# Second GAT layer: low halves of the projection issued one tile ahead, row maxima spread between the weight's splits, targets in groups of 4, 3 and 3

## The chip, the core and the metric

The kernel runs on one core of one Trainium2 chip. The metric is the device time of one execution in microseconds (us). TensorE is called PE in the profile, VectorE DVE, ScalarE ACT, GpSimd POOL and SyncE SP.

## The reference, cut to what matters

A graph of 1250 nodes and 20000 edges goes through a two-layer graph attention network (GAT) and then a relational convolution with 34 relations. The change lies in the second GAT layer, which has one head of 768 channels:

```
h1 = relu(gat_layer(h, W1, ..., heads=8, out_ch=128))        # 1250 x 1024
h  = h1 @ W2.T                                               # 1250 x 768, the second projection
e  = leaky_relu(a_src[src] + a_dst[dst], 0.2)                # one score for each edge
ex = exp(e - segment_max(e, dst)[dst])
out = segment_sum(ex / segment_sum(ex)[dst] * h[src], dst)   # the second attention
x  = x + out + b2;  h = relu(layernorm(x))                   # input of the relational part
```

The relational part takes the mean of the source rows for each pair (target, relation) and multiplies it by that relation's 768x768 weight.

## The kernel before

Nodes are padded to NT = 10 tiles of 128. The graph is held as a dense 1280 x 1280 matrix of edge counts, `CT`. Matrix products that need float32 accuracy are made of three products of rounded halves: high by high, high by low, low by high. ScalarE writes the rounded high half, and VectorE writes the low half as a difference. The kernel is a sequence of blocks. In each block every engine has its own program, and a block's end is a barrier for all five engines.

**The block of the second projection (lines 999 to 1238).** TensorE first makes prefix sums and the scores' products, then turns the weight W2 in KH = 8 slices of 768 columns (`turn`). For each slice ScalarE writes `w2hi` and VectorE `w2lo` (line 1108); `turn(k)` waits for the low half of slice k - 2, because two places in PSUM are used in turn. VectorE then writes the low half of node tile 0 (`low(0)`, line 1113), ten row maxima over masked scores (line 1119, one for each tile, 1280 columns read from PSUM) and eight small operations on 10 columns, the last of which signals `s_M2`. ScalarE's `high(1)` waits for `s_M2`, because its output lies over the mask.

For each node tile j TensorE does 48 matmuls (line 1224: 8 slices x 3 products x two widths, 512 and 256). It waits for `low(j)` before them. Behind them it does `sources(j - 1)`, 40 small matmuls (line 1212) on one-hot tables for four relations. This builds the table of source nodes for each (node, relation) pair. VectorE makes the tables in `one_hots(j)` (lines 1138, 1142, 1145) and takes the products in `sources(j)` (line 1154): four reductions, each written at an offset that `value_load` reads from SBUF into a register. The order on VectorE is

```
one_hots(0)
for j in range(1, NT):
    low(j)
    sources(j - 1)     # waits for TensorE's sources(j - 1), which stands behind its projection of tile j
    one_hots(j)
```

There are 34 relations, so `one_hots` has work for j = 0 to 8, and for two relations alone at j = 8. ScalarE copies a finished tile out of PSUM and then writes `high(j + 2)`.

GpSimd runs the first 80 of 176 indirect gathers of slot numbers in this block (line 178); the other 96 run in the next block. SyncE's program is: load W2; store the slot table; wait for `rows2`, which ScalarE writes after tile 1 (the shifted maxima, turned by TensorE behind tile 1's products); store them and read them back twice as rows; then a loop of 95 rounds (line 1023) that fills the unused tiles of `msg_dram` with finite numbers. The first 68 rounds only add to a semaphore. The last 27 issue two transfers of 384 KB each.

**The block of the second attention (lines 1240 to 1443).** The targets are handled in batches, `BATCH = ((0, 4), (4, 4), (8, 2))`: four, four and two target tiles. A unit is one batch with one tile of sources k, so there are 30 units. In each unit VectorE writes `larger(n)`, ScalarE its exponential, VectorE `weigh(n)` (times the counts), ScalarE `high(n)` and VectorE `low(n)`, on 128 columns for each target tile. TensorE then does six matmuls for each target tile (line 1442). `take_batch` scales a batch's sums out of PSUM into `x2`. It stands on VectorE behind `low` of the second unit of the next batch, and TensorE's first unit of that batch waits for each tile that it overwrites. The layer norm of a batch's tiles (`measure`, `root`, `norm`, `rows_out`) is spread over the next batch's units, one tile a unit from the third on. For the last batch it follows after the end. SyncE stores each row tile to `h_dram`, from which the relational part starts.

Of the kernel before, what the change touches and what calls it, by code (L numbers as in the profile page):

```python
# [16 lines left out]
NEGATIVE = -1e30  # L17
BIG = 3e38

NT = -(-NODES // P)  # L20
LAST = NODES - (NT - 1) * P
NP = NT * P
KD = DIM // P
HID = HEADS * HEAD_DIM
KH = HID // P
# [5 lines left out]
REL_TILES = (EDGES - RELATIONS) // P + 1 + RELATIONS  # L31
# [19 lines left out]
def gnn_kernel(nc, x, src, dst, etype, W1, as1, ad1, b1, W2, as2, ad2, b2,  # L51
# [3 lines left out]
    ALU, ACT, AX = mybir.AluOpType, mybir.ActivationFunctionType, mybir.AxisListType  # L55
    ds = bass.ds
# [23 lines left out]
    with top:  # L80
# [19 lines left out]
        def banks(b, n):  # L100

            return PSf[:, b * 512:b * 512 + n]
# [13 lines left out]
        rtab = keep("rtab", [P, REL_ROOM])  # L116
# [3 lines left out]
        rel_base = keep("rel_base", [1, RELATIONS], i32)  # L120
# [140 lines left out]
        mask = region_p[:, 0:UPPER].bitcast(bf16).rearrange("p (j s) -> p j s", s=NP)  # L261
# [688 lines left out]
        RQ = 4  # L950
# [5 lines left out]
        with ExitStack() as st:  # L956
# [7 lines left out]
            unused2 = region_h[:, REST:REST + NP]  # L964
# [4 lines left out]
            M2 = sb("M2", [P, NT])  # L969
# [26 lines left out]
            s_uv2d, s_uv2r, s_uv2b, s_uv2t, s_uv2, s_M2 = (sem(n) for n in (  # L996
                "uv2_products", "uv2_row", "u2_spread", "uv2_turned", "uv2_ready", "second_maxima"))

            with nc.Block() as block:
# [54 lines left out]
                def _(dve):  # L1054
                    v = nc.vector
# [47 lines left out]
                    link(v.scalar_tensor_tensor(first[:, :], trel[:, :], 1.0, first[:, :], ALU.add, ALU.mult))  # L1103
                    v.tensor_copy(next_rel[:, :], first[:, :]).then_inc(s_runs, 1)

                    for k in range(KH):
                        dve.wait_ge(s_w2h, k + 1)
                        v.tensor_tensor(w2lo[:, k, :], banks(2 * (k % 2), DIM), w2hi[:, k, :].bitcast(f32),
                                        ALU.subtract).then_inc(s_w2l, 1)

                    def low(j):
                        dve.wait_ge(s_h1h, j + 1)
                        v.tensor_tensor(h1lo[j % 2][:, :, :], hA[:, j, :, 0:HEAD_DIM], h1hi[j % 2][:, :, :].bitcast(f32),  # L1113
                                        ALU.subtract).then_inc(s_h1l, 1)

                    low(0)
                    dve.wait_ge(s_uv2b, 1)
                    for j in range(NT):
                        link(v.tensor_tensor_reduce(out=unused2, in0=mask[:, j, :], in1=banks(5, NP), scale=1.0,
                                                    scalar=NEGATIVE, op0=ALU.add, op1=ALU.max, accum_out=M2[:, j:j + 1]))  # L1120
                    dve.wait_ge(s_uv2, 1)
                    v.tensor_scalar(u2p[:, :], uv2[:, 0, :], 1.0 - NEG_SLOPE, None, ALU.mult)
                    v.tensor_scalar(u2n[:, :], uv2[:, 0, :], NEG_SLOPE, None, ALU.mult)
# [8 lines left out]
                    def relations(j):  # L1132
                        return range(j * RQ, min(RELATIONS, (j + 1) * RQ))

                    def one_hots(j):
                        n = len(relations(j))
                        for q, r in enumerate(relations(j)):
                            v.tensor_tensor(hot_place[:, q, :, :], pair_place[:, :, r:r + 1].to_broadcast([P, NT, P]),
                                            iota_b[:, :].unsqueeze(1).to_broadcast([P, NT, P]), ALU.is_equal)
                        if n:  # L1140
                            tiles = pair_tile[:, :, j * RQ:j * RQ + n].rearrange("p j q -> p q j").unsqueeze(3)
                            link(v.tensor_tensor(hot_tile[:, 0:n, :, :], tiles.to_broadcast([P, n, NT, NT]),
                                                 iota_b[:, 0:NT].unsqueeze(1).unsqueeze(1).to_broadcast([P, n, NT, NT]), ALU.is_equal))
                            hot = hot_tile[:, 0:n, :, :].rearrange("p q j t -> p q (j t)").unsqueeze(3)
                            v.tensor_tensor(tile_src[:, 0:n, :, :], hot.to_broadcast([P, n, NN, 2]),
                                            src_parts[:, :, :].unsqueeze(1).to_broadcast([P, n, NN, 2]), ALU.mult).then_inc(s_hp, 1)

                    def sources(j):
                        if relations(j):
                            dve.wait_ge(s_srcd, j + 1)  # L1150
                        for q, r in enumerate(relations(j)):
                            at = dve.value_load(rel_base[0:1, r:r + 1], min_val=0, max_val=REL_TILES - 1)

                            ins = v.tensor_reduce(rtab[:, ds(at, NT)], banks(4, RQ * 2 * NT)[:, q * 2 * NT:(q + 1) * 2 * NT].rearrange(
                                "p (a o) -> p a o", o=2), AX.X, ALU.add)
                            ins.then_inc(s_srct, 1)
                            dve.wait_ge(s_srct, r + 1)

                    one_hots(0)
                    for j in range(1, NT):  # L1160
                        low(j)
                        sources(j - 1)
                        one_hots(j)

# [73 lines left out]
        with ExitStack() as st:  # L1238
# [5 lines left out]
            work = [(region_p if home == "region_p" else region_h)[:, at:at + 512] for home, at in homes]  # L1244
            plo = [over(f"plo{u}", home, at, [P, 512]) for u, (home, at) in enumerate(homes)]
            phi = [over(f"phi{u}", home, at + 512, [P, 512]) for u, (home, at) in enumerate(homes)]
            BATCH = ((0, 4), (4, 4), (8, 2))
            UNITS = NT * len(BATCH)
            s_cto = sem("ct_out")
            rden2 = sb("rden2", [P, NT])  # L1250
# [654 lines left out]
```

## Time and profile before

| what | value |
|---|---|
| median of 3 runs | 2584.17 us (2582.37 to 2589.14) |
| the profiled execution, own time | 2601.09 us |
| its span, first to last instruction | 2599.3 us |
| mean granted clock of TensorE | 0.944 |
| busy share over the span | PE 88%, PEld 71%, DVE 56%, ACT 28%, POOL 26% |
| block of the second projection | about 705 to 974 us |
| block of the second attention | about 974 to 1117 us |

PEld is TensorE's weight load, which overlaps its matmuls. Busy shares are averages over stages that have different limits, so a change in one stage is read from that stage. In the timelines a row's bracket tells how long the engine stood idle before the instruction, and what ended the wait. A granted clock of 1.00 is 2.4 GHz, and 0.50 is 1.2 GHz.

### The profile page before, as it was taken

The numbers are of one execution on the slowest core, as the hardware profiler recorded it, in microseconds if no ns is written. First come the engines' busy times: TensorE is split into PE (matmuls) and PEld (weight loads), VectorE is DVE, ScalarE is ACT, GpSimd is POOL, SyncE is SP. The second block draws the span as 40 slices with busy tenths as digits, with TensorE's granted clock in tenths as the row PEclk, the third lists the DMA queues.
The fourth block names the chain that finished last, engine by engine and source line by source line (L and its number), as shares of the span: only waits on it lengthen the run. The fifth ranks groups of instructions, "written<-read, shape, count | busy, mean of one in ns | idle before, by whom it ended". The sixth has DMA issues, their size and how long they took to land. (4 is left out here: it accounts for less than half of the span.)

```text
span 2599.3 us, 45986 instructions
## 1 busy us (share of the span) xinstructions
PE 2297.7 (88%) x14439; PEld 1844.0 (71%) x14440; DVE 1446.3 (56%) x2089; ACT 718.8 (28%) x1013; POOL 682.5 (26%) x686
## 2 busy tenths in 40 slices
PE   7989895788874458859999999999999997999999
PEld 4666642778743447758888888888888885555878
DVE  8799898999754337633444444444444442343322
ACT  4267500556410004621322322222222220000210
POOL 0000000000065007703444444444111114776000
PEclk9999997899976779979999999999999998999999
DMA  4000010211102604143566556556556547888022
GB/s 160 2 1 0 23 41 32 72 41 41 39 14 98 250 1 167 50 176 110 182 203 209 182 199 213 182 190 215 189 182 217 189 150 263 304 292 287 1 63 78
DMA packets 129469, 344.87 MB, mean 133 GB/s; under 512 B 26579, under 2 KB 46078, under 8 KB 129268
## 3 DMA queue, kind: packets, MB, share of 16 engines
q1 hardware_dynamic: 72644, 163.17, 18.2%
q0 software_dynamic: 37168, 127.24, 15.2%
q10 hardware_dynamic: 19584, 53.49, 5.3%
q8 instruction: 46, 0.75, 0.1%
q14 instruction: 27, 0.22, 0.0%
HBM read 254.27 MB, written 89.56 MB: 132 GB/s over the span
## 5 line engine op out<-in xcount | busy, mean ns | idle before, releaser
L1650 PE MATMUL PS<-whi,ghi 128*128 (+1 forms) x1752 | 462.9, 345 | 0.0
L1650 PE MATMUL PS<-whi,glo 128*128 (+1 forms) x1752 | 459.7, 344 | 0.0
L1650 PE MATMUL PS<-wlo,ghi 128*128 (+1 forms) x1752 | 450.3, 338 | 0.0
L178 POOL DMA_INDIRECT slot_of<-slot_table,slot_at x176 | 181.6, 1032 | 919.8 <-DMA slot_table<-region_x 715.8
L1534 ACT CAST ghi<-PS 128x768 fp32r<-128x768 f32 x147 | 117.8, 802 | 752.6 <-issue 358.2
L1499 POOL DMA_INDIRECT region_h<-h_dram,rtab x137 | 146.8, 1072 | 585.8 <-PE PS L1636 570.0
L1650 PEld LDWEIGHTS PS<-whi,ghi 128*128 128x128 f32 x1752 | 271.0, 190 | 37.9
L1650 PEld LDWEIGHTS PS<-whi,glo 128*128 128x128 f32 x1752 | 269.0, 189 | 37.2
L1650 PEld LDWEIGHTS PS<-wlo,ghi 128*128 128x128 f32 x1752 | 266.1, 188 | 40.6
L1580 DVE TENSOR_TENSOR glo<-PS,ghi 128x768 fp32r<-128x768 f32 x147 | 140.8, 958 | 248.9 <-ACT ghi L1534 248.9
L1593 DVE COPY region_h<-PS 128x768 f32<-128x768 f32 x136 | 130.0, 956 | 250.1 <-PE PS L1650 247.0
L1770 PE MATMUL PS<-mg,hotd 128*128 128x512 f32 x704 | 230.6, 491 | 15.4 <-DMA mg<-msg_dram,slot_of 13.9
L939 PE MATMUL PS<-region_h,region_x 128*128 128x129 f32 x1600 | 197.9, 283 | 43.9 <-DVE region_x L901 43.9
L939 PEld LDWEIGHTS PS<-region_h,region_x 128*128 128x128 f32 x1600 | 188.8, 197 | 52.7 <-issue 30.2
L1770 PEld LDWEIGHTS PS<-mg,hotd 128*128 128x128 f32 x704 | 135.0, 192 | 110.9 <-issue 87.4
L1586 DVE TENSOR_TENSOR wlo<-wraw,whi 128x1536 f32 (+1 forms) x102 | 173.3, 1754 | 39.3 <-ACT whi L1539 39.3
L1716 POOL DMA_INDIRECT mg<-msg_dram,slot_of x176 | 169.2, 961 | 86.8 <-PE PS L1770 48.7
L1508 POOL DMA_INDIRECT weight<-inv_count,weight_at x176 | 174.9, 994 | 53.6 <-issue 53.6
L1224 PE MATMUL PS<-w2hi,h1hi 128*128 128x512 f32 (+1 forms) x160 | 50.6, 403 | 115.3 <-DVE h1lo L1113 115.3
L1539 ACT CAST whi<-wraw 128x1536 f32 (+1 forms) x102 | 144.1, 1477 | 14.6 <-issue 14.6
L1636 PE MATMUL PS<-ident,region_h 128*128 128x128 f32 x882 | 121.4, 274 | 26.3 <-DMA region_h<-h_dram 20.5
L747 PE MATMUL PS<-CT 128*128 128x512 bf16 x528 | 125.5, 346 | 5.4 <-DVE CT L704 3.2
(306 smaller groups left out, 3204.4 us busy)
## 6 DMA issues: line engine op xcount, KB each, us to landing
wraw<-in_L_gnn_W_rel_dram SPq DMA_DIRECT2D x34, 2304.0 KB
msg_dram<-region_h ACTq DMA_DIRECT2D x136, 384.0 KB
msg_dram<-CT SPq DMA_DIRECT2D x54, 384.0 KB, 3.6
region_p<-m_rows SPq DMA_DIRECT2D x10, 640.0 KB, 5.6
ct_dram<-CT SPq DMA_DIRECT2D x1, 6400.0 KB, 29.1
region_h<-ct_dram SPq DMA_DIRECT2D x10, 640.0 KB, 4.9
region_p<-in_L_gnn_W_dram SPq DMA_DIRECT2D x2, 3072.0 KB, 11.3
region_h<-uv_rows SPq DMA_DIRECT2D x8, 640.0 KB, 3.8
```

Of the source, the lines that this page charges most:

```text
L178: pool.indirect_dma_start(result[:, t:t + 1], None, table, bass.IndirectOffsetOnAxis(index[:, t:t + 1], 0)).then_inc(done[c % 2], 16)
L747: nc.tensor.matmul(banks(3 * g, 1536)[:, a:a + w], hot_dst[:, u, :], hot_src[:, u, a:a + w], start=(q == 0), stop=(q == GT - 1), skip_grou ...
L939: last = nc.tensor.matmul(PS[:, 4 * g + j // 3, (j % 3) * HCOLS:(j % 3 + 1) * HCOLS], tt[:, k % SLOTS, j * P:(j + 1) * P], hA[:, k, h, :], ...
L1499: pool.indirect_dma_start(gx[:, t % 2, :], None, h_dram, bass.IndirectOffsetOnAxis(rtab_i[:, t:t + 1], 0)).then_inc(s_gx[t % 2], 16)
L1508: pool.indirect_dma_start(weight[:, t:t + 1], None, inv_count, bass.IndirectOffsetOnAxis(weight_at[:, t:t + 1], 0)).then_inc(s_wload[c % 2 ...
L1539: nc.scalar.copy(whi[:, slot, k:k + 2, :].rearrange("p o k n -> p (o k n)"), wraw[:, k:k + 2, :].rearrange("p k n -> p (k n)")).then_inc(s ...
L1580: v.tensor_tensor(glo[:, u, :, :].rearrange("p k n -> p (k n)"), banks(6 * u, DIM), ghi[:, u, :, :].rearrange("p k n -> p (k n)").bitcast( ...
L1586: last = v.tensor_tensor(wlo[:, slot, k:k + 2, :].rearrange("p o k n -> p (o k n)"), wraw[:, k:k + 2, :].rearrange("p k n -> p (k n)"), wh ...
L1593: v.tensor_copy(mo[:, u, :], banks(2 + 2 * u, DIM)).then_inc(s_mo, 1)
L1650: last = nc.tensor.matmul(banks(2 + 2 * u, DIM)[:, a:a + w], g[:, u, k, :], w_[:, slot, k, a:a + w].rearrange("p o n -> p (o n)"), start=( ...
L1716: pool.indirect_dma_start(mg[:, u, :], None, msg_dram, bass.IndirectOffsetOnAxis(slot_of[:, t:t + 1], 0)).then_inc(s_mg[u], 16)
L1770: last = nc.tensor.matmul(banks(2 * g, DIM)[:, a:a + w], hotd[:, u, :], mg[:, u, a:a + w], start=(q == 0), stop=(q == GT - 1))
```

## The change

Three things in `gnn_kernel` change.

1. Six of the ten row maxima move ahead of `low(0)`: from slice 2 on, one follows each slice's low half. VectorE waits for `s_uv2t` before slice 2's low half. The last four follow `low(0)`.
2. `low(1)` comes ahead of `one_hots(0)`, and in round j VectorE issues `low(j + 1)` ahead of `sources(j - 1)`. In `sources` all the register loads come first, ahead of the wait for TensorE; before, each stood in front of its own reduction, behind the wait for the reduction before.
3. The second attention's batches have 4, 3 and 3 targets. There are still 30 units and as many matmuls.

```diff
+                    def maximum(j):
+                        link(v.tensor_tensor_reduce(out=unused2, in0=mask[:, j, :], in1=banks(5, NP), scale=1.0,
+                                                    scalar=NEGATIVE, op0=ALU.add, op1=ALU.max, accum_out=M2[:, j:j + 1]))
+
                     for k in range(KH):
                         dve.wait_ge(s_w2h, k + 1)
+                        if k == 2:
+                            dve.wait_ge(s_uv2t, 1)
                         v.tensor_tensor(w2lo[:, k, :], banks(2 * (k % 2), DIM), w2hi[:, k, :].bitcast(f32),
                                         ALU.subtract).then_inc(s_w2l, 1)
+                        if k >= 2:
+                            maximum(k - 2)
...
                     low(0)
-                    dve.wait_ge(s_uv2b, 1)
-                    for j in range(NT):
-                        link(v.tensor_tensor_reduce(out=unused2, in0=mask[:, j, :], in1=banks(5, NP), scale=1.0,
-                                                    scalar=NEGATIVE, op0=ALU.add, op1=ALU.max, accum_out=M2[:, j:j + 1]))
+                    for j in range(KH - 2, NT):
+                        maximum(j)
...
                     def sources(j):
-                        if relations(j):
+                        at = [dve.value_load(rel_base[0:1, r:r + 1], min_val=0, max_val=REL_TILES - 1) for r in relations(j)]
+                        if at:
                             dve.wait_ge(s_srcd, j + 1)
                         for q, r in enumerate(relations(j)):
-                            at = dve.value_load(rel_base[0:1, r:r + 1], min_val=0, max_val=REL_TILES - 1)
-
-                            ins = v.tensor_reduce(rtab[:, ds(at, NT)], ...
+                            ins = v.tensor_reduce(rtab[:, ds(at[q], NT)], ...
                             ins.then_inc(s_srct, 1)
                             dve.wait_ge(s_srct, r + 1)
 
+                    low(1)
                     one_hots(0)
                     for j in range(1, NT):
-                        low(j)
+                        if j + 1 < NT:
+                            low(j + 1)
                         sources(j - 1)
                         one_hots(j)
...
-            BATCH = ((0, 4), (4, 4), (8, 2))
+            BATCH = ((0, 4), (4, 3), (7, 3))
```

## Rows read from the trace of the kernel before

**Rows 1.** Groups of instructions by line, 745 to 974 us: busy, mean, idle before.
```profile
L1224 PE MATMUL PS<-w2hi,h1hi 128*128 128x512 f32 (+1 forms) x160 | 50.6, 403 | 115.3 <-DVE h1lo L1113 115.3
```

**Rows 2.** Timeline, one round of the projection: start us, duration us, instruction, [idle <-releaser].
```profile
780.01 1.16 PE L1212 MATMUL PS<-region_p,region_h 128*128 128x20 bf16 x40
...
781.96 0.18 DVE L1154 TENSOR_REDUCE rtab<-PS 128x20 f32 x1 [12.45 <-PE PS L1212]
...
784.97 5.70 DVE L1138 TENSOR_TENSOR region_h<-pair_place,iota_b 128x1280 bf16<-128x1280 bf16 x4
...
792.10 1.22 DVE L1113 TENSOR_TENSOR h1lo<-region_h,h1hi 128x1024 fp32r<-128x1024 f32 x1
...
793.37 1.01 PE L1224 MATMUL PS<-w2hi,h1hi 128*128 128x512 f32 x2 [12.20 <-DVE h1lo L1113]
...
798.48 0.51 PE L1224 MATMUL PS<-w2hi,h1hi 128*128 128x512 f32 x2
...
803.36 0.51 PE L1224 MATMUL PS<-w2hi,h1lo 128*128 128x512 f32 x2
```

**Rows 3.** Timeline, weight's splits, row maxima and tile 0 of the projection.
```profile
734.39 0.96 DVE L1108 TENSOR_TENSOR w2lo<-PS,w2hi 128x768 fp32r<-128x768 f32 x1 [1.07 <-ACT w2hi L1041]
...
743.58 1.23 DVE L1113 TENSOR_TENSOR h1lo<-region_h,h1hi 128x1024 fp32r<-128x1024 f32 x1
744.72 1.48 DVE L1119 CUSTOM_DVE_ANT_0 region_h<-region_p,PS 128x1280 f32<-128x1280 bf16 x1
...
755.21 0.51 PE L1224 MATMUL PS<-w2hi,h1lo 128*128 128x512 f32 x2
...
758.49 1.49 DVE L1119 CUSTOM_DVE_ANT_0 region_h<-region_p,PS 128x1280 f32<-128x1280 bf16 x1
...
761.29 1.04 ACT L1033 CAST h1hi<-region_h 128x1024 fp32r<-128x1024 f32 x1 [17.75 <-DVE shifted L1129]
```

**Rows 4.** Timeline of SyncE's DMA queue, the projection's block.
```profile
782.02 0.31 SPq L1014 DMA_DIRECT2D m_rows<-region_p  x1
...
831.19 52.34 SPq L1023 DMA_DIRECT2D msg_dram<-CT  x54
```

**Rows 5.** Waits of SyncE's queue: us in total, times, longest.
```profile
SPq L999 <- PEq L999: 89.4, 1, 89.4
```

**Rows 6.** Timeline of ScalarE at the start of the second attention.
```profile
973.90 0.83 ACT L1301 CAST vhi<-region_h 128x768 fp32r<-128x768 f32 x1 [2.07 <-PEq L999]
```

**Rows 7.** Busy time by stretch: engines, granted clock, DMA share, GB/s.
```profile
850.00:860.00 10.00, 2.46 (x49) 2.07 (x47) 2.48 (x6) 1.74 (x2) 0.00 (x0) 0.78 1.02 397
...
1145.00:2090.00 945.00, 945.00 (x5661) 831.58 (x5660) 422.15 (x368) 246.57 (x233) 316.43 (x310) 1.00 0.56 188
```

**Rows 8.** Waits of TensorE in the second attention, 979 to 1106 us.
```profile
PE PS L1442 <- DVE plo L1365: 16.1, 10, 7.6
```

**Rows 9.** Timeline of TensorE, units of the second attention.
```profile
1050.44 0.62 PE L1442 MATMUL PS<-vhi,phi 128*128 128x512 f32 x2 [0.60 <-DVE plo L1365]
...
1055.52 0.62 PE L1442 MATMUL PS<-vhi,phi 128*128 128x512 f32 x2 [0.59 <-DVE plo L1365]
...
1086.43 0.62 PE L1442 MATMUL PS<-vhi,phi 128*128 128x512 f32 x2 [2.26 <-DVE plo L1365]
...
1091.07 1.01 PE L1442 MATMUL PS<-vhi,phi 128*128 128x512 f32 x2 [1.39 <-DVE plo L1365]
```

**Rows 10.** Timeline, end of the second attention and the next stage's start.
```profile
1104.84 0.52 PE L1442 MATMUL PS<-vhi,plo 128*128 128x512 f32 x2
...
1105.52 0.94 POOL L178 DMA_INDIRECT slot_of<-slot_table,slot_at  x1 [0.31 <-issue]
...
1108.65 0.16 DVE L1403 RECIPROCAL rstd<-rstd 128x1 f32<-128x1 f32 x1 [0.42 <-ACT rstd L1316]
...
1110.60 0.16 DVE L1403 RECIPROCAL rstd<-rstd 128x1 f32<-128x1 f32 x1 [0.42 <-ACT rstd L1316]
...
1117.22 1.41 SPq L1485 DMA_DIRECT2D wraw<-in_L_gnn_W_root_dram  x3
```

More of the change, by code:

```diff
@@ L1148, in sources @@
                     def sources(j):
-                        if relations(j):
+                        at = [dve.value_load(rel_base[0:1, r:r + 1], min_val=0, max_val=REL_TILES - 1) for r in relations(j)]
+                        if at:
                             dve.wait_ge(s_srcd, j + 1)
                         for q, r in enumerate(relations(j)):
-                            at = dve.value_load(rel_base[0:1, r:r + 1], min_val=0, max_val=REL_TILES - 1)
-                            ins = v.tensor_reduce(rtab[:, ds(at, NT)], banks(4, RQ * 2 * NT)[:, q * 2 * NT:(q + 1) * 2 * NT].rearrange(
+                            ins = v.tensor_reduce(rtab[:, ds(at[q], NT)], banks(4, RQ * 2 * NT)[:, q * 2 * NT:(q + 1) * 2 * NT].rearrange(
                                 "p (a o) -> p a o", o=2), AX.X, ALU.add)
```

## The prediction

> **What bounds the kernel now.** I read the busy shares and the slices first. TensorE leads, but its stages differ. The relational loop is full: 945 us with TensorE busy throughout at a granted clock of 1.00 [rows 7]. Nothing in the change touches it, so it shifts as a whole. Next I read the groups by line of the second projection. TensorE stands idle 115.3 us there, and every microsecond of it ends at VectorE's low half [rows 1]. The reader is to see a wait that always has the same releaser.
>
> The timeline of one round tells why [rows 2]. TensorE ends the small products of tile 0's relations at 781.17 and starts tile 2's projection at 793.37. In these 12.2 us VectorE does four reductions (781.96 to 784.97), the one-hot tables (784.97 to 792.10) and only then the low half (1.22). The products run from 793.37 to 803.87, which is 10.5 us, because they begin after a long idle time at a low clock: the first pair of matmuls took 1.01. From 798.48 on, 15 pairs start at a spacing of 4.88/14 = 0.349 us. A round is 12.2 + 10.5 + about 1 = 23.7 us.
>
> Then I asked who else has to reach the block's end. SyncE waits 89.4 us at the barrier and the next block starts at 973.90, so SyncE arrives at 884.5 [rows 5, 6]. Its chain starts with the store of the maxima at 782.02, and its last 54 transfers go out from 831.19 to 883.53 [rows 4]. It is hidden by 89 us now. It is what I expect to be late next.
>
> In the second attention TensorE waits only 16.1 us for VectorE's low halves, 7.6 of it the start [rows 8].
>
> **The low halves one tile ahead.** A tile's products need 24 pairs x 0.349 = 8.4 us at the full clock, and the small products 1.2 (1.16 in [rows 2]). With small gaps TensorE's round is 9.7 us. VectorE's round is one-hot tables and their successors 7.13, low half 1.22, four reductions of 0.18 with short waits 0.9: together 9.25. To that come the four register loads. Now four reductions take 3.01 us with 0.18 each, so wait and load cost about 0.75 for each [rows 2]. Moved together ahead of the wait, the loads cost nothing if they run while the low half and the last table are computed, and 4 x 0.75 = 3.0 if nothing covers them. No row shows such a cover. So the round lies between 9.7 (TensorE sets it) and 12.3 (VectorE sets it). I take 11, where the loads start with the low half and outlast it. What the low half waits for is early: ScalarE writes the high half of tile j + 1 as soon as the products of tile j - 1 are over. Queued behind this wait on VectorE are the reductions and tables, for which only the small products wait.
>
> **The maxima between the splits.** VectorE starts slice 2's low half at 734.39 [rows 3]. Each of the six steps from there takes 0.9 for the split and 1.53 for a maximum (nine steps from 744.72 to 758.49), 14.6 in all. So low(0) starts at 749.0, not at 743.58: 5.4 us later. The turns of the next slices are in time, since a step of 2.43 is longer than the pace of the splits now (743.58 - 734.39 over six, 1.53). Tile 0's products, which end now at 755.72, end at 761.1. This is a cost on the path. In return only four maxima are left behind low(0): 749.0 + 1.14 + 6.1 = 756.25, plus the small operations 1.27 (as now from 760.02 to 761.29), then high(1) 1.04 and low(1) 1.22: ready at 759.9, before tile 0 is done. Tile 1 runs from 761.1 to 769.5 at the full clock. Now it ends at about 780.0 [rows 2].
>
> **Which engine ends the block.** SyncE's store of the maxima comes 2.0 us after the end of tile 1's products (782.02 against 780.01, [rows 2, 4]): 771.6, so 10.4 us earlier. What follows on its queue is unchanged (the round trip, 68 empty rounds, 27 rounds of two transfers). It arrives at 884.5 - 10.4 = 874.1. TensorE and VectorE have the small products of tile 0 behind them at about 771, and then eight rounds. At 11 us a round, less 4 in the last (two relations), they end at 855; at 9.7 at 848, at 12.3 at 865. All three lie ahead of 874.1. SyncE decides as long as a round stays under (874.1 - 771)/8 = 12.9 us. GpSimd's 96 gathers in the next block take from 973.9 to 1106.5, 1.38 each [rows 6, 10]; 80 of them from 734 at the latest end by 844, also ahead. With half a microsecond for the barrier the next block starts at 874.6. The gain is 973.9 - 874.6 = **99.3 us**; without SyncE it would be 118. Some 19 us of what TensorE wins are then spent waiting.
>
> The transfers run at 397 GB/s with all DMA engines busy [rows 7]. The Trainium skill (DMA: Bandwidth & Descriptors, Specifications) gives about 358 GB/s as a core's limit to HBM. The 54 transfers of 393 KB would take 59.3 us by that figure, and the block would end 7 us later; the trace disagrees, with 52.3 us for these very transfers, and the measurement decides.
>
> **The groups of 4, 3 and 3.** The matmuls are the same 300 pairs. At 3 x 0.35 a target, a unit of four, three and two targets needs 4.2, 3.15 and 2.1 us. In the four units that carry a layer norm, ScalarE and VectorE set the pace: 5.08 with four targets, 4.64 with two [rows 9]. I take 4.86 for three. The second group goes from 4 x 5.08 + 6 x 4.2 = 45.5 to 4 x 4.86 + 6 x 3.15 = 38.3. The third goes from 4 x 4.64 + 6 x 2.1 = 31.2 to 3 x 4.86 + 7 x 3.15 = 36.6. The sum is -1.8. The end has one norm more, 1.95 us (1108.65 to 1110.60, [rows 10]); the additional take lies beside TensorE's last unit. Net 0. Bounds: a gain of 4 if the waits between the groups shrink as well; GpSimd allows little more, for its last gather ends at 1106.46, and the next stage begins at 1117.22. A loss of 4 if two steps of each additional norm are exposed.
>
> **Sum.** 2601.1 - 99.3 - 0 = 2501.8 for the profiled execution. It is 16.9 us above the median of the runs; scaled by 2584.17/2601.09, the median becomes 2485.5. I say **2485**.
>
> **Rivals.**
> - *SyncE does not set the end.* If its loop is quicker in the timed runs than in the profiled one, TensorE and VectorE end the block at 855: gain 118, 2466. For it: the profiled execution is 0.65% slower than the others, and the trace doesn't say where. Against it: 52.3 us of SyncE's 102 are transfers at full DMA share. Chance 0.08.
> - *The transfers run slower.* They begin now at 821, where gathers may still run up to 844. A fifth of the rate lost over these 23 us costs 4.6: 2490. Chance 0.05.
> - *VectorE's round passes 12.9 us.* At 15 the block ends at 771 + 120 - 4 = 887: gain 87, 2498. It needs loads dearer than 0.75 each with no cover. Chance 0.04.
> - *The change does not overlap anything.* If the tables and products still took turns, only the loads' waits would go: 20.7 a round, end at 933, gain 41, 2543. The wait table speaks against it: only the low half stands between the two. Chance 0.02.
> - *Slower than before: the clock.* With TensorE nearly without pause from 750 on, the grant could fall in the relational loop. Work at 1.2 GHz takes twice as long there; it decides from 99/945 = 10.5% of the loop's work on, and at 15% costs 142: 2628. Against it stand 945 us at 1.00 with TensorE busy all the time. Chance 0.02.
>
> **How the numbers follow.** The forecast with its own spread (5 us on each side, from the attention's bounds and the barrier) has 0.78, and 0.01 is left for anything else. The range from 2466 to 2494 holds the forecast, the slower transfers and half of the first rival. A measurement of this kernel tells 0.3% (8 us) from no change. All cases but the last rival end more than that below 2584: faster 0.97, same 0.01, slower 0.02.
>
> **What would show it.** In the changed profile TensorE's idle time at line 1224 falls from 115.3 to under 20 us, tile 1's products directly follow tile 0's, and after them the starting spacing is 0.349 throughout. SyncE's wait at the projection's barrier is near zero; every other engine waits there, TensorE about 20 us. The store of the maxima goes out near 771.6. The block begins near 874.6, and the second attention keeps 143 us. The prediction is wrong if SyncE still waits at that barrier, if VectorE's round is over 12.9 us, or if the loop behind it loses its full clock.

## The result, and the profile after

| | median, us | lowest to highest | runs |
|---|---|---|---|
| before | 2586.65 | 2582.37 to 2600.62 | 4 |
| after | 2489.99 | 2485.78 to 2503.51 | 4 |

The ratio is 0.9626, with a 95% interval from 0.9572 to 0.968: 96.7 us less. The profiled execution took 2485.78 us (span 2484.0). Against the profiled execution of before that is 115.3 less, and not all of it belongs to the change. The block starts, taken from SyncE's first transfer in each block, divide it:

| stage | before | after | difference | predicted |
|---|---|---|---|---|
| block of the second projection | 269.99 | 171.98 | -98.0 | -99.3 |
| block of the second attention | 142.37 | 142.04 | -0.3 | 0 |
| relational loop, up to the next block | 1048.33 | 1031.83 | -16.5 | 0 |

The third row is scatter. Over the thirteen profiled executions of this study the loop took between 1030 and 1048 us, and kernels that contain all three parts of the change stand at both ends (1030.4 and 1047.9 among those below). Timed runs of one and the same kernel scatter by as much: the four runs before spread over 18.3 us and the four after over 17.7. The medians, 96.7 us apart, fit the two blocks' 98.3. So small effects are read here from the durations of the two blocks, not from medians. A block's duration comes from one execution for each kernel, and it scatters too: an edit that should do nothing to the projection's block moved it by 1.1 us below. The attention's -0.3 is also a matter of luck; the section on groups of 4, 4 and 2 shows why.

Groups of instructions by line after the change, 720 to 880 us, answering to [rows 1]:

```profile
L1231 PE MATMUL PS<-w2hi,h1hi 128*128 128x512 f32 (+1 forms) x160 | 43.1, 351 | 6.0 <-DVE h1lo L1121 6.0
```

TensorE's idle time at VectorE's low half fell from 115.3 to 6.0 us. That is one wait, ahead of tile 0. The mean of a matmul fell from 403 to 351 ns too. Before, each tile began at a low clock behind its pause, with first pairs of 1.01 us [rows 2]; now only tile 0 does.

Timeline of the kernel after, one round (start us, duration us, instruction, [idle <-releaser]), answering to [rows 2]:

```profile
781.40 1.22 DVE L1121 TENSOR_TENSOR h1lo<-region_h,h1hi 128x1024 fp32r<-128x1024 f32 x1
...
781.54 1.17 PE L1219 MATMUL PS<-region_p,region_h 128*128 128x20 bf16 x40
...
782.67 0.62 PE L1231 MATMUL PS<-w2hi,h1hi 128*128 128x512 f32 x2
783.08 1.11 DVE L1159 TENSOR_REDUCE rtab<-PS 128x20 f32 x4 [0.46 <-PE PS L1219]
...
784.23 5.70 DVE L1144 TENSOR_TENSOR region_h<-pair_place,iota_b 128x1280 bf16<-128x1280 bf16 x4
...
791.35 1.22 DVE L1121 TENSOR_TENSOR h1lo<-region_h,h1hi 128x1024 fp32r<-128x1024 f32 x1
791.49 1.17 PE L1219 MATMUL PS<-region_p,region_h 128*128 128x20 bf16 x40 [0.18 <-DVE region_p L1151]
```

The large products (L1231) follow the small ones (L1219) with no bracket: they find their low half ready. VectorE has no gap but 0.46 us, and its round from 781.40 to 791.35 is 9.95 us. The one short bracket on TensorE ends at VectorE's table (L1151). Both engines are nearly full, and VectorE sets the pace by a hair.

Timeline of the kernel after, splits, maxima and tiles 0 to 2, answering to [rows 3]:

```profile
739.51 0.96 DVE L1114 TENSOR_TENSOR w2lo<-PS,w2hi 128x768 fp32r<-128x768 f32 x1
740.38 1.48 DVE L1107 CUSTOM_DVE_ANT_0 region_h<-region_p,PS 128x1280 f32<-128x1280 bf16 x1
...
741.90 0.96 DVE L1114 TENSOR_TENSOR w2lo<-PS,w2hi 128x768 fp32r<-128x768 f32 x1
...
751.49 1.23 DVE L1121 TENSOR_TENSOR h1lo<-region_h,h1hi 128x1024 fp32r<-128x1024 f32 x1
...
752.86 0.98 PE L1231 MATMUL PS<-w2hi,h1hi 128*128 128x512 f32 x2 [6.00 <-DVE h1lo L1121]
...
761.12 1.23 DVE L1121 TENSOR_TENSOR h1lo<-region_h,h1hi 128x1024 fp32r<-128x1024 f32 x1 [1.12 <-ACT h1hi L1033]
```

A step is 2.39 us (739.51 to 741.90). This block began 1.94 us later than before's (706.80 against 704.86), so `low(0)` at 751.49 is 6.0 us later in its block, and `low(1)` is ready at 762.35 while TensorE still works on tile 0.

SyncE's DMA queue after the change, answering to [rows 4]:

```profile
773.82 0.31 SPq L1014 DMA_DIRECT2D m_rows<-region_p  x1
...
823.30 53.37 SPq L1023 DMA_DIRECT2D msg_dram<-CT  x54
878.78 0.39 SPq L1286 DMA_DIRECT2D region_x<-in_x_dram  x1
```

SyncE's waits after the change, 860 to 1025 us (us in total, times, longest), answering to [rows 5]; L999 is the barrier behind the projection and L1282 the one behind the attention:

```profile
SPq L1282 <- PEq L1282: 1.6, 1, 1.6
...
SPq L999 <- PEq L999: 0.2, 1, 0.2
```

Waits of all engines after the change, 740 to 880 us:

```profile
ACT vhi L1308 <- PEq L999: 23.8, 1, 23.8
DVE region_x L1352 <- PEq L999: 23.7, 1, 23.7
```

Before, SyncE waited 89.4 us at this barrier. Now it waits 0.2, and ScalarE and VectorE wait 24 for it. The last of its transfers is issued by 876.67, and ScalarE begins the attention at 877.84, where it began at 973.90 [rows 6].

Busy time by stretch after the change (engines in the order PE, PEld, DVE, ACT, POOL; then granted clock, DMA share, GB/s), answering to [rows 7]:

```profile
800.00:810.00 10.00, 9.82 (x90) 8.45 (x89) 9.07 (x12) 1.75 (x2) 7.87 (x8) 1.00 0.02 0
830.00:840.00 10.00, 9.86 (x91) 8.51 (x90) 7.31 (x11) 1.75 (x2) 3.09 (x3) 1.00 1.03 405
...
1050.00:2040.00 990.00, 990.00 (x6022) 884.15 (x6021) 442.47 (x388) 255.57 (x243) 327.83 (x318) 1.00 0.56 188
```

The clock stays at 1.00 (2.4 GHz) in the projection and in the loop behind it.

TensorE's units with a layer norm, and the attention's end, two stretches of the timeline after the change, answering to [rows 9] and [rows 10]:

```profile
945.91 0.61 PE L1449 MATMUL PS<-vhi,phi 128*128 128x512 f32 x2 [1.43 <-DVE plo L1372]
...
950.78 0.62 PE L1449 MATMUL PS<-vhi,phi 128*128 128x512 f32 x2 [1.44 <-DVE plo L1372]
```

```profile
1009.19 0.94 POOL L178 DMA_INDIRECT slot_of<-slot_table,slot_at  x1 [0.30 <-issue]
...
1015.57 1.03 ACT L1329 ACTIVATE hR<-region_x,nmr,rstd 128x768 f32<-128x768 f32 x1 [0.43 <-DVE nmr L1411]
1020.82 1.41 SPq L1492 DMA_DIRECT2D wraw<-in_L_gnn_W_root_dram  x3
```

A unit of three targets with a norm takes 4.87 us; I had estimated 4.86. TensorE's work in this block, from its first matmul (883.05) to its last (1007.74), takes 124.7 us, against 126.2 before. Yet in this execution the block keeps its length. The experiments say why.

### The profile page after: what moved, and what is told of

It reads as the page before. It is cut to its first block and busy times, and to the rows that moved or that the text cites. A ratio compares the mean times of both kernels' runs of the same rounds, so it can differ in the third digit from the quotient of the medians.

```text
span 2484.0 us, 45947 instructions
## 1 busy us (share of the span) xinstructions
PE 2253.1 (91%) x14395; PEld 1831.3 (74%) x14440; DVE 1446.1 (58%) x2089; ACT 716.6 (29%) x1011; POOL 692.7 (28%) x686
## 5 line engine op out<-in xcount | busy, mean ns | idle before, releaser
L1657 PE MATMUL PS<-whi,glo 128*128 (+1 forms) x1752 | 447.9, 336 | 0.0
L178 POOL DMA_INDIRECT slot_of<-slot_table,slot_at x176 | 188.5, 1071 | 816.5 <-DMA slot_table<-region_x 717.7
L747 PE MATMUL PS<-CT 128*128 128x512 bf16 (+1 forms) x484 | 115.8, 343 | 14.1 <-DVE CT L704 7.7
L1643 PEld LDWEIGHTS PS<-ident,region_h 128*128 128x128 f32 x882 | 102.9, 141 | 33.7 <-DMA region_h<-h_dram 21.7
## 6 DMA issues: line engine op xcount, KB each, us to landing
wraw<-in_L_gnn_W_rel_dram SPq DMA_DIRECT2D x34, 2304.0 KB, 12.9
```

The source lines that it names most:

```text
L178: pool.indirect_dma_start(result[:, t:t + 1], None, table, bass.IndirectOffsetOnAxis(index[:, t:t + 1], 0)).then_inc(done[c % 2], 16)
L1643: last = nc.tensor.transpose(banks(6 * u, DIM)[:, k * P:(k + 1) * P], gx[:, u, k * P:(k + 1) * P], ident[:, :])
L1657: last = nc.tensor.matmul(banks(2 + 2 * u, DIM)[:, a:a + w], g[:, u, k, :], w_[:, slot, k, a:a + w].rearrange("p o n -> p (o n)"), start=( ...
```

## The experiments

Unless said otherwise an experiment starts from the kernel after. "Projection" and "attention" are the durations of the two blocks in the profiled execution (171.98 and 142.04 in the kernel after).

No run has the low halves one tile ahead and nothing else. That they bring nearly all of the gain follows from the other parts: without the grouped register loads the projection takes 171.28 us, without the new groups 171.76, with the maxima put back 176.49, and the kernel before with only the maxima moved takes 268.78.

### SyncE's fills ahead of its wait

My theory was that SyncE's program ends the projection's block, and that the order of that program costs some 20 us: it waits for `rows2` first and only then runs the 95 rounds of fills, which need nothing from the projection.

```diff
-                    sp.wait_ge(s_rows, 2)
-                    ... store of rows2, and its two loads
                     ... the loop of fills
+                    sp.wait_ge(s_rows, 2)
+                    ... store of rows2, and its two loads
```

> The changed kernel with SyncE's fill loop moved ahead of its wait for the turned maxima. Theory (SyncE sets the end of the projection's block): SyncE's loop runs from about 720 to 822 us, so the block ends when VectorE's last reductions do, at 854.4; the next block starts near 855 in place of 878, 23 us earlier, and the whole is 23 us shorter than the changed kernel (about 0.9535 of the kernel before). Rival (the round on TensorE and VectorE sets the end): no difference to the changed kernel, 0.9626. Rival (transfers slowed by gathers or W2's load): the loop ends later than 822 but well ahead of 855, same result as the theory.

Measured: median 2471.77, ratio 0.952 (0.9494 to 0.9546). Projection 154.80, 17.2 less than the kernel after. SyncE now waits 36.9 us at the barrier. SyncE's queue in this kernel:

```profile
762.42 56.48 SPq L1018 DMA_DIRECT2D msg_dram<-CT  x54
819.31 0.87 SPq L1023 DMA_DIRECT2D m_rows<-region_p  x1
```

Timeline of one round in it:

```profile
793.57 1.17 PE L1219 MATMUL PS<-region_p,region_h 128*128 128x20 bf16 x40 [1.97 <-DVE region_p L1151]
...
797.18 1.11 DVE L1159 TENSOR_REDUCE rtab<-PS 128x20 f32 x4 [2.54 <-issue]
```

Busy time by stretch in it:

```profile
800.00:810.00 10.00, 9.31 (x88) 8.00 (x87) 7.05 (x9) 1.75 (x2) 7.87 (x8) 1.00 0.95 364
```

That SyncE set the end is shown. But the gain is smaller than the 23 us expected, and the round's timeline has the reason. The rounds take 12.0 us while the fills run. VectorE's reductions wait 2.54 us for "issue", where the quiet round above waits 0.46 for TensorE. What stands there in the program, and is not counted as busy, is the four register loads. From the start of the low half to the first reduction it is 3.5 us or more here (781.62 to 785.16 in the round before) and 1.68 in the quiet round. The DMA share is 0.95 here and 0.02 there. Two sections below, moving the loads removes these waits. The attention's block took 145.17 us here, 3.1 more than in the kernel after; that comes from the profiled execution of the kernel after (see the groups of 4, 4 and 2) and not from this edit.

### The same fills in the kernel before

This is the control: the same edit without the change.

> The kernel before with SyncE's fill loop moved ahead of its wait for the turned maxima. Theory (SyncE was hidden by 89 us there): the projection's block keeps its 270 us, ratio 1.00. Rival (SyncE's loop or its transfers cost the block something by themselves): the block is shorter by 10 us or more. A small change either way, up to 3 us, can come from register loads, which the last traces showed to take 1.1 to 1.5 us in place of 0.75 while the fills run.

Measured: median 2598.10 against 2598.90 for the kernel before on the same chip, ratio 1.0002 (0.9978 to 1.0025). SyncE's waits in this kernel:

```profile
SPq L999 <- PEq L999: 149.3, 1, 149.3
```

Its wait at the barrier grew from 89.4 to 149.3 us, and the projection's block took 268.93 us against 269.99. The same edit is worth nothing that a median shows before the change, 1.1 us of the block at most, and 17 us of the block after it.

### The register loads back in front of each reduction

```diff
-                        at = [dve.value_load(rel_base[0:1, r:r + 1], ...) for r in relations(j)]
-                        if at:
+                        if relations(j):
                             dve.wait_ge(s_srcd, j + 1)
                         for q, r in enumerate(relations(j)):
-                            ins = v.tensor_reduce(rtab[:, ds(at[q], NT)], ...
+                            at = dve.value_load(rel_base[0:1, r:r + 1], ...)
+                            ins = v.tensor_reduce(rtab[:, ds(at, NT)], ...
```

> The changed kernel with each register load back in front of its own reduction. Theory (SyncE sets the end): VectorE's round grows from 9.96 us to 7.13 + 1.22 + 3.0 + 0.9 = 12.3, its last reduction ends near 873, still ahead of SyncE at about 877.5: the block's end and the whole time stay within 2 us of the changed kernel. Rival (the round sets the end): 8 x 2.3 = 18 us longer than the changed kernel.

Measured: median 2495.77, ratio 0.9595 (0.957 to 0.962), projection 171.28. Reductions in this kernel's timeline, before the fills begin and beside them, and the block's end:

```profile
787.25 0.18 DVE L1159 TENSOR_REDUCE rtab<-PS 128x20 f32 x1 [0.75 <-DVE rtab L1159]
...
837.95 0.18 DVE L1159 TENSOR_REDUCE rtab<-PS 128x20 f32 x1 [1.12 <-issue]
...
839.57 0.18 DVE L1159 TENSOR_REDUCE rtab<-PS 128x20 f32 x1 [1.44 <-issue]
...
876.90 0.18 DVE L1159 TENSOR_REDUCE rtab<-PS 128x20 f32 x1 [1.20 <-issue]
877.61 0.83 ACT L1308 CAST vhi<-region_h 128x768 fp32r<-128x768 f32 x1 [3.04 <-PEq L999]
```

A quiet round takes 12.2 us (784.36 to 796.59) instead of 9.96, so moving the loads is worth 2.3 us a round. Beside the fills the gap before a reduction is 1.0 to 1.5 us where it is 0.75 otherwise, and a round grows to 14.3 us (low halves at 833.92 and 848.21). The block keeps its length, but with nothing to spare. VectorE's last reduction ends at 877.08, later than the 873 expected, while the last transfer is issued by 876.26. SyncE waits 0.4 us at the barrier, and ScalarE starts the next block 0.53 us behind VectorE, about the distance found below where VectorE ends the block. VectorE and SyncE arrive together here: grouping the loads is what gave VectorE its 24 us of slack.

The Trainium skill (DMA: Bandwidth & Descriptors, Latency and other measured facts) gives about 600 ns as the floor of a `tensor_load`. If the Trainium skill means register loads like these, the quiet gap of 0.75 us agrees with it. The Trainium skill also says that a DMA never contends with a compute engine (SBUF — State Buffer, Who interferes with whom). The tables, reductions and low halves agree: they kept their durations of 5.70, 0.18 and 1.22 us beside the fills. The register loads are what grew. No run here tells which path they share with the fills.

### Fills first, and the loads under the tables

If the loads are dear only when something waits for them, they can be issued behind the four place tables and run while VectorE computes those.

```diff
+                    at_of = {}
...
                         ... the four tables on pair_place
+                        at_of[j] = [dve.value_load(rel_base[0:1, r:r + 1], ...) for r in relations(j)]
                         ... the tables on pair_tile
...
-                        at = [dve.value_load(rel_base[0:1, r:r + 1], ...) for r in relations(j)]
+                        at = at_of[j]
```

> The fill loop ahead, and each round's register loads issued right behind the four place tables, in front of the wait for the tile table, so that some 4 us of VectorE's work cover them. Theory (the rounds of 12.0 us during the fills come from register loads that take longer while the DMA engines are full): all rounds are 9.7 to 10 us and the block takes 148 to 149 us, 6 less than with the loads behind the low half. Rival (the fills slow the tables, the reductions or TensorE itself): rounds stay at 12.0 during the fills and the block at 154.8.

Measured: median 2465.95, ratio 0.9507 (0.9475 to 0.9538), projection 145.71. Its ratio is the lowest of the study. The interval overlaps that of the fills alone; the two blocks tell the kernels apart, 291.5 us against 300.0. The projection came out 2 to 3 us below the 148 to 149 expected. Its timeline beside running fills, and at the block's end:

```profile
782.25 1.17 PE L1222 MATMUL PS<-region_p,region_h 128*128 128x20 bf16 x40
...
791.97 1.17 PE L1222 MATMUL PS<-region_p,region_h 128*128 128x20 bf16 x40
793.29 1.11 DVE L1162 TENSOR_REDUCE rtab<-PS 128x20 f32 x4 [0.24 <-PE PS L1222]
```

```profile
851.07 0.49 DVE L1162 TENSOR_REDUCE rtab<-PS 128x20 f32 x2 [4.24 <-PE PS L1222]
852.10 0.83 ACT L1311 CAST vhi<-region_h 128x768 fp32r<-128x768 f32 x1 [0.84 <-PEq L999]
```

Every round is 9.73 us now, fills or not, with no bracket on TensorE. It is what the prediction gave as TensorE's own bound, 9.7. The block is 9.1 us shorter than with the fills alone, and five rounds (772.50 to 821.16 against 772.04 to 829.70) account for 9.0. The block ends with TensorE's last products and VectorE's reductions on them: ScalarE starts the next block 0.54 us behind VectorE.

### The maxima

Three kernels take the interleaving of the maxima apart: all ten behind `low(0)` in the kernel after; the same with the fills first; and the interleaving alone in the kernel before.

```diff
                     for k in range(KH):
                         dve.wait_ge(s_w2h, k + 1)
-                        if k == 2:
-                            dve.wait_ge(s_uv2t, 1)
                         ... low half of slice k
-                        if k >= 2:
-                            maximum(k - 2)
...
-                    for j in range(KH - 2, NT):
+                    dve.wait_ge(s_uv2b, 1)
+                    for j in range(NT):
                         maximum(j)
```

> The changed kernel with all ten row maxima behind the low half of tile 0. Theory: tile 0's products start 5.4 us earlier, but the second tile's low half waits for the maxima and comes about 18.8 us after tile 0's start (now 8.1), so TensorE stands idle about 8 us with its clock falling, tile 1 takes 10.5 in place of 8.7 and ends about 4.5 us later than now; SyncE's store of the maxima and with it the block's end come 4.5 us later. Rival (interleaving costs 5.4 us on the path and gives nothing back): 5 us shorter than the changed kernel.

> The changed kernel with the fill loop ahead and all ten maxima behind the low half of tile 0. Theory: with SyncE out of the way the maxima's place shows on TensorE alone: the block takes 154.8 + 4.5 = 159.3 us. Rival (interleaving costs 5.4 us at the start and gives it back nowhere): 149.4 us.

> The kernel before with only the maxima spread between the splits. Theory: tile 0's products start 5.4 us later, but the maxima end 3.8 us earlier (757.5 for 761.3), the tables and the low half of tile 1 follow them, and everything behind moves with them: the block takes 3.8 us less, 266.2. Rival (the 5.4 us are on the path): 275 us.

Measured: the first has median 2496.13, ratio 0.9614 (0.9585 to 0.9643), projection 176.49. TensorE and SyncE in its timeline:

```profile
748.52 0.98 PE L1228 MATMUL PS<-w2hi,h1hi 128*128 128x512 f32 x2 [3.18 <-DVE h1lo L1117]
...
767.19 1.01 PE L1228 MATMUL PS<-w2hi,h1hi 128*128 128x512 f32 x2 [8.77 <-DVE h1lo L1117]
```

Tile 0 starts 5.3 us sooner in its block than in the kernel after (40.8 us into it against 46.1), and TensorE then stands 8.77 us before tile 1. The block is 4.5 us longer. With the fills first (median 2485.80, ratio 0.957, 0.9538 to 0.9602) the projection is 158.50 against 154.80, so the interleaving is worth 3.7 us there. In the kernel before (median 2598.93, ratio 1.0001, 0.9979 to 1.0023) the block is 1.2 us shorter (268.78 against 269.99), where 3.8 were expected. That is no more than the 1.1 us that the moved fills alone made there, so it can't be told from nothing. The lead was there at first: tile 2's low half came 4.3 us earlier in its block (82.9 us into it against 87.2). Most of it went in the products of tiles 6 to 8. Tile 6's took 11.2 us at a granted clock of 0.73, where they took 9.8 at 0.85 in the kernel before.

### Groups of 4, 4 and 2 again

> The changed kernel with the second attention in groups of 4, 4 and 2. Theory (the regrouping is worth about nothing): the attention's block takes 142.4 us in place of 142.0, the whole is the same within 1 us. Rival (the regrouping is a real part of the gain, as TensorE's idle of 16 us in the layer norm's units suggests): 5 us or more longer.

Measured: median 2490.92, ratio 0.9596 (0.9568 to 0.9624), projection 171.76, attention 142.72 against 142.04. By these two executions the regrouping does nothing. To see what ended this block I put GpSimd's last gather beside the next block's first transfer:

| kernel | last gather starts, us into the block | next block's first transfer |
|---|---|---|
| before | 130.67 | 142.37 |
| after | 130.41 | 142.04 |
| groups of 4, 4 and 2 | 131.03 | 142.72 |
| maxima behind | 133.60 | 145.72 |
| fills first, early loads | 133.67 | 145.76 |

The distance is 11.6 to 12.1 us in all of them, and in the five other executions with 96 gathers in this block. ScalarE's last output row, by contrast, starts 5.25 to 9.44 us ahead of the next block in these ten. SyncE waits at this barrier, 1.6 us in the kernel after and 5.8 us with the fills first and early loads. So its stores are not last. That made GpSimd the new theory.

The gathers also answer what the regrouping does. The first 24 run beside the first group, which has four targets in every kernel; the last 72 run mostly beside the two later groups, which differ:

| executions | first 24 gathers, us | last 72, us | attention, us |
|---|---|---|---|
| four kernels with 4, 4, 2 | 36.2 to 37.3 | 93.2 to 93.9 | 142.4 to 143.0 |
| kernel after (4, 3, 3) | 33.4 | 96.3 | 142.0 |
| five more kernels with 4, 3, 3 | 36.2 to 37.6 | 95.8 to 96.4 | 144.7 to 145.8 |

Groups of 4, 3 and 3 slow the last 72 gathers by 2 to 3 us in every execution, and the block with them. The profiled execution of the kernel after doesn't show it, because its second and third gathers took 0.95 and 1.17 us, where they took 2.4 to 3.1 in the nine others. Why the gathers run slower beside these groups is not shown.

### A sixth target of the gathers in the projection's block

```diff
-S_SECOND, W_SECOND, W_PAIRS = 5, 0, 4
+S_SECOND, W_SECOND, W_PAIRS = 6, 0, 4
```

> The kernel after the change with one number changed: while it runs the projection, GpSimd does six of the ten targets' first steps of its next walk ahead of the attention instead of five (96 slot gathers of some 1.10 us instead of 80), and it is idle there from 833 to 878 us. Theory 1: the attention's block ends with GpSimd's last slot gather (in six kernels the next block began 11.6 to 12.1 us behind it), so a target's 16 gathers less in the attention take its block from 142.0 to about 140.4 us, where TensorE's own end and SyncE's stores (its wait behind them was 1.6 us) take over; the projection's block stays at 172. Time about 1.5 us below the kernel after the change. Theory 2: the batches of targets on TensorE set the attention's end: the block stays within 0.4 us of 142.0, and no time is gained.

The expectation speaks of targets and steps; what moves is one chunk of 16 gathers, of eleven.

Measured: attention 140.20, 1.8 us less than the kernel after. Timeline of this kernel, SyncE's fills and the attention's end:

```profile
823.38 55.05 SPq L1023 DMA_DIRECT2D msg_dram<-CT  x54
```

```profile
993.29 1.16 POOL L178 DMA_INDIRECT slot_of<-slot_table,slot_at  x1 [0.30 <-issue]
```

SyncE's waits in it, 860 to 1025 us:

```profile
SPq L999 <- PEq L999: 0.2, 1, 0.2
SPq L1282 <- PEq L1282: 0.2, 1, 0.2
```

The last gather now starts 27.5 us ahead of the next block (1020.74), and SyncE waits 0.2 us at L1282: its stores set the end. So GpSimd did end this block. The ten executions with 96 gathers in it took 142.0 to 145.8 us, the three with 80 took 139.4 to 140.7. But the sixteen gathers run now beside the fills, whose issue takes 55.05 instead of 53.37 us, and the projection grew to 173.13. The two blocks together are 313.3 against 314.0, and the median of 2498.91 (ratio 0.9651, 0.9619 to 0.9683) can't be told from the kernel after; the 1.5 us that I expected below it are less than any median here can show.

### All of it together, and with both groupings

> SyncE's fills ahead of its wait, register loads behind the four place tables, and six targets of GpSimd's walk in the projection's block. Theory 1 (GpSimd ends both blocks in that kernel): its walk now ends some 4 us behind TensorE's last round in the projection's block, which goes from 145.7 to about 149.5 us, and the attention's block goes from 145.8 to about 140.5: 290 us for the two against 291.5 without the sixth target, so 1 to 3 us less than that kernel. Theory 2 (TensorE's batches set the attention's end): the attention stays near 145.8 and the projection only grows, the two blocks 4 us more.

> The kernel of the run before with the second attention in groups of 4, 4 and 2 targets. If GpSimd no longer ends the attention's block there, the regrouping of the change shows its own worth: by the sizes in the trace (TensorE's end 1.5 us earlier with 4, 3, 3; the last group's stores 2 us more) the block differs by 0.3 to 1.5 us, with 4, 3, 3 the shorter. If GpSimd still ends it, the two blocks are the same within 0.4 us.

Measured: with 4, 3, 3 median 2482.42, ratio 0.9592 (0.9567 to 0.9617), projection 154.74, attention 140.68. With 4, 4, 2 median 2481.23, ratio 0.9587 (0.9556 to 0.9617), projection 154.58, attention 139.44. Timeline of the kernel with 4, 3, 3 at the projection's end and at the attention's:

```profile
851.08 0.49 DVE L1162 TENSOR_REDUCE rtab<-PS 128x20 f32 x2 [4.23 <-PE PS L1222]
852.07 0.94 POOL L178 DMA_INDIRECT slot_of<-slot_table,slot_at  x1 [0.30 <-issue]
861.18 0.83 ACT L1311 CAST vhi<-region_h 128x768 fp32r<-128x768 f32 x1 [9.91 <-PEq L999]
```

```profile
999.00 1.03 ACT L1332 ACTIVATE hR<-region_x,nmr,rstd 128x768 f32<-128x768 f32 x1 [0.43 <-DVE nmr L1414]
1002.81 1.41 SPq L1495 DMA_DIRECT2D wraw<-in_L_gnn_W_root_dram  x3
```

The attention's end in the kernel with 4, 4, 2:

```profile
997.31 1.03 ACT L1332 ACTIVATE hR<-region_x,nmr,rstd 128x768 f32<-128x768 f32 x1 [0.42 <-DVE nmr L1414]
1001.13 1.41 SPq L1495 DMA_DIRECT2D wraw<-in_L_gnn_W_root_dram  x3
```

Two things follow. First, GpSimd is not done when its last gather is. VectorE ends at 851.57 and SyncE has waited 38.3 us, but ScalarE goes on at 861.18, 8.2 us behind the end of the last gather in the trace (853.01). The kernel with 4, 4, 2 has the same 8.2 (852.57 to 860.74). I had counted 4 us for the sixth chunk; it cost 9.0, so the two blocks together are 295.4 us, not 290, and longer than the 291.5 of the kernel without it. In that kernel, where the 80th gather is over by 831, the next block starts 0.54 us behind VectorE.

Second, with GpSimd out of the way the block with 4, 3, 3 is 1.2 us longer here, where I expected it to be the shorter. In both kernels the next block's first transfer comes 3.8 us behind the start of the last output row tile, so SyncE's stores end it. With 4, 3, 3 TensorE is done 0.95 us earlier in the block (129.04 against 129.99), the last of the takes starts 0.7 us earlier (130.0 against 130.7), and then three layer norms follow instead of two, 1.95 us each. But this is one execution of each. The last output row's start can be read in all thirteen: 135.5 to 137.1 us into the block with 4, 4, 2 and 135.8 to 137.3 with 4, 3, 3. On this path the grouping makes no difference that these executions can tell.

## Why the prediction was right, point by point

- **SyncE is late next.** Right, and the main step. Its wait went from 89.4 to 0.2 us, and ScalarE and VectorE waited 24 for it. Moving its fills took 17 us off the block after the change and no more than 1.1 before it.
- **The store of the maxima comes 10.4 us earlier.** Measured from the block's start it comes at 67.02 instead of 77.16: 10.1.
- **The rest of SyncE's program is unchanged.** Nearly. The fills took 53.4 us instead of 52.3; they now share the first 10 us with GpSimd's gathers. The rival "the transfers run slower" asked for 4.6 us and got 1.1. With sixteen gathers more beside them they took 55.05, and 55.5 to 57.0 in the kernels where gathers run all along.
- **A round of 11 us.** The term was mis-sized: 9.96. The loads cost nothing that shows in a quiet round, where I had let them outlast the low half. Beside the fills they do cost: the first reductions then wait 2.22 us for issue, and that round is 11.7 us. The prediction took every load at 0.75 us, fills or not, so its upper bound of 12.3 us was too low beside the fills: with the loads back in front of each reduction a round took 14.3, above the 12.9 of the rival in which VectorE ends the block, and VectorE did reach the end. It didn't matter for the time, since SyncE set the end, but ScalarE and VectorE waited 24 us for it instead of 19.
- **`low(0)` 5.4 us later.** 6.0 by the block's own start. Tile 1 followed tile 0 without a pause, as worked out.
- **The block 99.3 us shorter.** 98.0: 0.3 from the store, 1.1 from the fills.
- **The attention unchanged.** The number was right (-0.3) by luck, and one step of the working was wrong. I summed TensorE's gain (1.8, measured 1.5) and the norm's cost (1.95) as if they set the end, and named GpSimd as a bound that "allows little more". These two terms do about cancel: the last output row starts at the same time with either grouping. But GpSimd's gathers end the block, which the sixth chunk shows for the kernel after and the same distance in the table makes likely for the kernel before. The new groups slow those gathers by 2 to 3 us. In the profiled execution an unusually quick start of the gathers hid it; in the five other kernels with these groups and 96 gathers the block took 144.7 to 145.8 us, 2.3 to 3.4 more than before.
- **The sum.** By the two blocks the profiled execution should have been 2601.09 - 98.3 = 2502.8. It was 2485.78, and the relational loop's 16.5 us account for nearly all of the difference. That it stands so close to the forecast of 2485 is luck. The scaled forecast, 2485, was 5 us below the median of 2489.99. Of these, 1.0 is the two blocks' error, and 2.5 is that the kernel before itself stood at 2586.65 in the runs of the comparison and at 2584.17 in the runs shown. The rest, 1.5, is inside the scatter.
- **The clock.** It stayed at 1.00 through the loop.

What stays open: which of GpSimd's steps fills the 8 us behind its last gather, why its gathers run slower beside groups of 4, 3 and 3, why two of them were so quick in one execution, and what sets the 16 us of scatter in the relational loop at the same granted clock. Whether a part of GpSimd's gathers could run in a block other than these two was not tried.

## What to carry to other kernels

When an engine's long wait goes, look up what every other engine waits at the same barrier. The least slack among those that the change doesn't speed up, plus what it moves their start forward, is the ceiling of the gain: here 89.4 and 10.1 us for SyncE, against 98.0 measured. Work in such a program that needs no result of the block belongs ahead of its first wait. That edit can be tested before the change, and shows nothing then. A block's end that stays put when its busiest engine gets faster may have another owner; put each engine's last instruction beside the next block's start over several runs. The one at a constant distance is the suspect, even when the trace shows it idle for microseconds before the barrier, and taking work from it is the test. One execution before and one after can agree by luck: here the same reading over ten executions showed a cost that the first pair hid.

## What the runs showed of the hardware that was not expected

- Register loads on VectorE slow down beside saturated DMA engines: with a load in front of each reduction, the gap before it is 0.75 us with the DMA share at 0.02, and 1.0 to 1.5 us at 1.02. Issued behind the place tables, rounds take 9.73 us beside the fills (DMA share 0.96), and no load shows.
- GpSimd reached the projection's barrier 8.2 us after the end of its last indirect gather as the trace shows it, in both kernels in which it came last there.
- Indirect gathers beside bulk transfers cost the transfers little: 54 transfers took 52.3 us with none beside them, 53.4 with 10 us of gathers, 55.1 with 32 us, and 55.5 to 57.0 with gathers all along.
- GpSimd's gathers depend on what runs beside them: the last 72 in the attention's block took 93.2 to 93.9 us beside groups of 4 and 2 targets, and 95.8 to 96.4 beside groups of 3 and 3.
- The relational loop, which no edit touches, takes 1030.4 us in one execution and 1047.9 in another. TensorE is busy throughout at a granted clock of 1.00 both before and after, yet it does 5661 matmuls in 945 us (5.99 a us) in one [rows 7] and 6022 in 990 us (6.08 a us) in the other.
